# The rotary additions moved from GpSimd to VectorE in a cross-attention and feed-forward kernel

## The diff under test

VectorE does each addition itself, directly behind the two products; GpSimd's `rotate` and its calls are gone. VectorE waits for its own products, and from the third unit on for the transposes that free the buffer of `rot`.

```diff
@@ gpsimd
-            def rotate(r):
-                pool.wait_ge(rope_mul, r + 1)
-                if r >= 2:
-                    pool.wait_ge(tq_full, r)
-                nc.gpsimd.tensor_tensor(rot[:, r % 2], t1[:, r % 2], t2[:, r % 2], ALU.add).then_inc(rot_ok, 1)
-
@@
-            rotate(0)
-            rotate(1)
-            rotate(2)
             for s in range(NG):
                 softmax(s)
-                if s == 0:
-                    rotate(3)
-                if s + 2 < NG:
-                    rotate(NTH_ROPE["q", s + 2])
@@ vector, rope_products(r)
-                if r >= 2:
-                    dve.wait_ge(rot_ok, r - 1)
                 q = projected(*ROPES[r])[:]
                 tt(t1[:, r % 2].rearrange("p (h d) -> p h d", h=GH), q.rearrange("p (h d) -> p h d", h=GH), cos, ALU.mult)
 
                 tt(t2[:, r % 2].rearrange("p (h t d) -> p h t d", h=GH, t=2),
                    q.rearrange("p (h t d) -> p h t d", h=GH, t=2)[:, :, ::-1, :], sin, ALU.mult).then_inc(rope_mul, 1)
+                dve.wait_ge(rope_mul, r + 1)
+                if r >= 2:
+
+                    dve.wait_ge(tq_full, r)
+                tt(rot[:, r % 2], t1[:, r % 2], t2[:, r % 2], ALU.add).then_inc(rot_ok, 1)
```

## The computation

```python
q = (layernorm(x) @ Wq) ; k = ctx @ Wk ; v = ctx @ Wv     # 32 query heads, 8 key/value heads, D = 128
q = q * cos + rotate_half(q) * sin                        # rotary embedding, also of k
k = k * cos + rotate_half(k) * sin
attn = softmax(where(mask == 0, -1e9, q @ k.T / sqrt(D)))
x = x + (attn @ v) @ Wo
x = x + ffn(layernorm(x))                                 # low rank: U1, V1, silu(gate) * up, U2, V2
```

## The kernel as it stood

| | |
|---|---|
| time, median of 3 runs | 110.72 us (110.48 to 110.89) |
| the profiled execution, its own time | 110.16 us |
| its span, slowest core | 108.3 us |
| spans of the 8 cores | 106.6 to 108.3 us |
| TensorE busy | 100.1 us, 92% |
| VectorE busy | 75.0 us, 69% |
| ScalarE busy | 67.9 us, 63% |
| GpSimd busy | 28.6 us, 26% |
| `rot` additions on GpSimd | 10 of mean 1504 ns, 15.0 us |
| rotary products on VectorE (queries) | 16 of mean 681 ns, 10.2 us |
| low parts on VectorE | 33 of mean 1195 ns, 38.3 us |
| chain of waits, by engine | PE 62%, DMA 25%, SP queue 5%, ACT 2% |

### One profiled run, no edit

How to read it: one execution, slowest core, us unless ns; L and a number is a source line. 1 busy time by engine, 2 the same in 40 slices (tenths; PEclk the granted TensorE clock), 3 DMA queues, 4 the chain that set the end, 5 groups by cost and what they waited for, 6 DMA issues and landing times.

```text
span 108.3 us, 1580 instructions; the slowest of 8 cores (106.6 to 108.3 us)
## 1 busy us (share of the span) xinstructions
PE 100.1 (92%) x520; PEld 74.1 (68%) x520; DVE 75.0 (69%) x125; ACT 67.9 (63%) x154; POOL 28.6 (26%) x28
## 2 busy tenths in 40 slices
PE   6997699898979979999999999999999999999980
PEld 6961345375738656768877768679686779899950
DVE  0436028715996997999799999957985975736521
ACT  5206061329848299999887969788989170396510
POOL 3040004750198503407350406150402000040000
PEclk9999999999999999999999999999999999999999
DMA  3999999999999999998998868304999930000002
GB/s 64 268 280 216 312 342 377 326 336 330 354 339 354 333 351 318 357 324 312 303 293 272 230 290 221 166 6 133 265 294 312 356 103 0 0 6 3 0 0 97
DMA packets 6615, 25.02 MB, mean 231 GB/s; under 512 B 1104, under 2 KB 1584, under 8 KB 4432
## 3 DMA queue, kind: packets, MB, share of 16 engines
q1 hardware_dynamic: 6416, 24.80, 71.7%
q0 software_dynamic: 48, 0.13, 0.3%
q10 hardware_dynamic: 144, 0.00, 0.1%
HBM read 24.67 MB, written 0.26 MB: 230 GB/s over the span
## 4 chain that ended last, share of the span: by engine, by line
PE 62%; DMA 25%; SPq 5%; ACT 2%; issue 1%; DVE 1%; DVEq 0%; ACTq 0%
PE YB L585 19%; PE QB L585 18%; DMA raw<-wq_d 17%; DMA raw<-first_d 8%; PE SB L626 5%; PE OB L649 5%; SPq L219 5%; PE TQ L612 3%; PE OB L756 2%; PE QB L763 2%; ACT wh L287 1%; PE TP L636 1%; PE OB L675 1%; PE SB L741 1%; PE TQ L767 1%
## 5 line engine op out<-in xcount | busy, mean ns | idle before, releaser
L419 DVE TENSOR_TENSOR wl<-raw,wh 128x1024 fp32r<-128x1024 f32 (+1 forms) x33 | 38.3, 1195 | 3.9 <-ACT wh L287 3.9
L287 ACT ACTIVATE wh<-raw 128x1024 fp32r<-128x1024 f32 (+1 forms) x33 | 32.0, 1003 | 8.0 <-DMA raw<-wq_d 3.1
L253 POOL TENSOR_TENSOR rot<-t 128x512 f32<-128x512 f32 x10 | 15.0, 1504 | 13.6 <-DVE t L419 13.6
L263 POOL TENSOR_TENSOR probs<-probs,rinv 128x256 f32<-128x256 f32 x8 | 8.9, 1112 | 27.8 <-DVE rinv L509 27.8
L585 PE MATMUL YB<-wh,oh 128*128 128x512 f32 x28 | 12.1, 431 | 0.0
L419 DVE TENSOR_TENSOR t<-QB,rope 128x512 f32<-128x512 f32 x16 | 10.2, 681 | 1.6 <-PE QB L585 1.5
L356 ACT ACTIVATE probs<-sm,rmax 128x64 f32<-128x64 f32 x32 | 10.7, 341 | 0.7 <-DVE rmax L504 0.7
L585 PE MATMUL QB<-wh,xh 128*128 128x512 f32 x24 | 11.1, 463 | 0.0
L585 PE MATMUL YB<-wh,ol 128*128 128x512 f32 x28 | 11.1, 396 | 0.0
L585 PE MATMUL YB<-wl,oh 128*128 128x512 f32 x28 | 11.1, 395 | 0.0
L626 PEld LDWEIGHTS SB<-kT,qT 128*128 128x128 f32 x64 | 8.2, 191 | 2.1 <-ACT qT L287 1.2
(11 more groups left out here) (114 smaller groups left out, 167.1 us busy)
## 6 DMA issues: line engine op xcount, KB each, us to landing
raw<-wo_d SPq DMA_DIRECT2D x8, 1024.0 KB, 7.1
raw<-wq_d SPq DMA_DIRECT2D x6, 1024.0 KB, 14.5
raw<-first_d SPq DMA_DIRECT2D x16, 256.0 KB, 9.0
v<-v_d SPq DMA_DIRECT2D x1, 1376.0 KB, 12.0
raw<-wk_d SPq DMA_DIRECT2D x1, 1024.0 KB, 12.3
raw<-wv_d SPq DMA_DIRECT2D x1, 1024.0 KB, 16.7
u<-u_d SPq DMA_DIRECT2D x1, 640.0 KB, 11.2
cf<-ctxT_d SPq DMA_DIRECT2D x1, 256.0 KB, 3.2
```

The source lines that it names most:

```text
L253: nc.gpsimd.tensor_tensor(rot[:, r % 2], t1[:, r % 2], t2[:, r % 2], ALU.add).then_inc(rot_ok, 1)
L263: nc.gpsimd.tensor_tensor(columns(g), columns(g), per_row(rinv, g), ALU.mult).then_inc(sm_ok, 1)
L287: return nc.scalar.activation(dst, src, ACT.Copy)
L419: return nc.vector.tensor_tensor(o, a, b, op)
```

## Measured

Change in run time: +0.95%.

The changed kernel takes 112.03 us (median of 19 runs, 110.95 us the fastest) against 110.89 us for the kernel before in the same sessions. The ratio is 1.0095, 95% interval 1.0066 to 1.0124: slower by about 1.05 us. Medians here hold disturbed runs as well; the ratios leave them out.

The account below looks back on a forecast made before the run. From 42 us on TensorE was taken to bound the kernel, with VectorE almost as full. The 110.72 us base plus a 0.4 us stall at group 4's probabilities gave about 111.1 us, range 110.3 to 112.3.

Parts of the forecast that it names:

- three additions of 0.70 us, less 0.53 us of idle time: VectorE's queue ahead of query group 4's reciprocal: it moves about 1.5 us, to 66.1, and TensorE stalls 0.4 us.
- the early additions fall in the stage that is paced by weight transfers, and should cost nothing: Early additions moved to VectorE: hidden in the stage paced by weight transfers, cost nothing.
- TensorE did not wait for them in the late stages, so that gains little: Rotated rows come some 0.6 us earlier after the products; little gain, as TensorE had not waited for them late.
- No second stall at the last rotated rows: Last rotated rows ready near 74.2 us, against TensorE's 74.00 plus the 0.4 already lost: no further stall.
- The strongest way to the other side: GpSimd's additions slow VectorE through a shared SBUF path; without them, end near 110.0 us; faster by over 0.5% given 0.12.

## Afterwards

### Why the prediction was right in its direction and short in its size

The prediction was 111.1 us, a loss of 0.4 us, the range 110.3 to 112.3 us; measured was a loss of about 1.05 us. It got one stall right and missed another, and a later start of the first scores with it. The measured time lies in the range because the range was wide, and not because the sum held the right terms.

**The main cause.** Before the change VectorE was already busy 27.08 of the 28 us between 42 and 70 us, where TensorE was busy all 28, so additions put on it pile up as lag. The reciprocal of the softmax sums of query group 4 slipped by 1.58 us against TensorE, GpSimd's scaling behind it took 0.61 us, and TensorE stood 0.48 us in front of the probability transposes of that group. The interval between the scores of groups 5 and 6 grew from 7.21 to 7.92 us, which is 0.71 of the 1.08 us that the changed kernel loses between the scores of group 0 and those of group 7. With the additions of query groups 3 to 7 put back on GpSimd it was 7.21 us again, and the time was 1.0034 (0.9996 to 1.0072) of the kernel before instead of 1.0095 (1.0066 to 1.0124). The intervals of the two ratios overlap a little; the stage tells them apart on every core.

**That step was forecast well.** It was that three additions of 0.70 us, less 0.53 us of idle time, move this reciprocal by about 1.5 us and cost a stall of 0.4 us. Measured: 1.58 us, and 0.48 us of idle time; set against the scores, the transposes began 0.65 us later (1.48 us behind them instead of 0.83). The forecast of 0.4 us was a little small beside these 0.65 us: it took the time at which TensorE wanted the probabilities from the chain of waits, 66.56 us, while the timeline has the transposes start at 66.40 us. That three of the five additions carry it is read from their places in VectorE's queue; they were not put back one by one.

**The step that failed: "the early additions fall in the stage that is paced by weight transfers, and should cost nothing".** In this stage, between the scores of groups 0 and 2, TensorE stood 1.05 us for the probabilities of group 0 on every core. VectorE makes the products and the addition of query group 1 and of the second key unit ahead of group 0's reciprocal, and GpSimd's scaling then took 1.50 us. Before, the reciprocal came 1.95 us ahead of the next scores (30.67 against 32.62 us, core 3); after, 0.24 us behind them (33.20 against 32.96 us). With the additions of query group 1 and of the second key unit alone put back on GpSimd this stall was gone, and the two intervals took 15.99 us, against 16.41 us changed and 16.05 us before. The rows of core 3, VectorE and TensorE, first of the kernel before and then of the changed one:

```profile
30.67 0.17 DVE L509 RECIPROCAL rinv<-rsum 128x4 f32<-128x4 f32 x1
...
32.62 1.00 PE L626 MATMUL SB<-kT,qT 128*128 128x64 f32 x8
33.45 0.39 PE L636 MATMUL TP<-ident,probs 128*128 128x128 f32 x2
```

```profile
32.96 1.00 PE L616 MATMUL SB<-kT,qT 128*128 128x64 f32 x8
33.20 0.17 DVE L499 RECIPROCAL rinv<-rsum 128x4 f32<-128x4 f32 x1
...
35.01 0.44 PE L626 MATMUL TP<-ident,probs 128*128 128x128 f32 x2 [1.05 <-POOL probs L257]
```

On seven of the eight cores the transfers gave no shelter, for TensorE did not wait for any in this stage of the kernel before. On the eighth, core 0, the forecast holds in part: a late transfer had already cost it time there, and the change took only 0.32 us more between its first and last scores.

**The same step failed a second time, ahead of the first scores.** With the additions of the first key unit and of query group 0 on VectorE, TensorE waited for the low part behind them, 0.75 to 1.20 us on six of the eight cores of the changed kernel, and the first scores began at 26.36 instead of 25.34 us (medians of the cores). With these two additions alone put back on GpSimd they began at 25.30 us, and the span of the median core was 108.05 us, 1.00 us above the kernel before; the 1.08 us lost between the scores account for all of it. Three kernels that kept both additions on VectorE had 0.4 to 0.5 us in the same measure that nothing between the scores accounts for.

**The step on the gain, "TensorE did not wait for them in the late stages, so that gains little", was true of the late stages and silent on this one.** TensorE had waited 0.69 us for one rotated unit, and it no longer does: the interval between the scores of groups 0 and 1 fell from 7.54 to 6.80 us. Between the scores of groups 0 and 2 there is therefore a gain of 0.74 us and a loss of 1.10 us, net 0.36.

**No second stall at the last rotated rows: right.** On core 0 they were ready at about 75.5 us and transposed at 76.35 us, inside the chain of TensorE's own work.

**The strongest way to the other side, that VectorE's own instructions would get faster without GpSimd beside them: real, and too small.** The low parts fell from 38.3 to 37.3 us in all, and most of that is one instruction that had taken 2.31 us beside an addition of GpSimd and takes 1.22 us now. Against it stand 6.9 us of additions.

**One other order did not cure it.** With all additions on VectorE and the reciprocals of groups 0 and 4 moved ahead, the ratio was 1.0114 (1.0074 to 1.0153), no better. TensorE then waited 0.20 and 0.27 us for low parts (core 3), and GpSimd's scaling at group 4 took 1.50 instead of 0.61 us because a low part ran beside it. Once VectorE lags, moving one instruction up pushes another back. Whether a third order would do better was not tried.

**Open:** how much of the later start reaches the time. The time goes by the slowest core, and the starts of one kernel's cores lie over 1 us apart with the arrival of the first weights. With the first two additions on GpSimd the ratio was 1.0084 (1.0042 to 1.0127), not to be told apart from 1.0095, although the median core gained. That the 1.08 us lost between the scores equal the 1.05 us in time is thus not shown to be more than chance.

### What to carry to other kernels

Work taken from a slow engine that has time and given to a fast one that has none can lose, though it halves in length: here 1.50 us became 0.69 us and the kernel became 1% slower. Ask of each engine's queue what stands behind the inserted instruction, how far ahead of its reader the result comes (here the scaled probabilities were ready at 65.41 us and transposed at 66.40 us, so that 0.99 us of lag was free and 1.58 us was not), and add up the lag over all stages since the queue last sat idle. Do so in the early stages too, and read there, on every core, whether the paced engine waits for transfers at all before taking their slack as shelter.

### What the runs showed of the hardware

A GpSimd instruction on SBUF and a VectorE instruction with two SBUF inputs hold each other up. The scaling of 128x256 elements took 0.61 us beside VectorE's products from PSUM and 1.50 us beside its low parts, in two kernels in which only the order differs. The other way round, in the kernel before, one low part of 128x1024 took 2.31 us (longest of 33) while a GpSimd addition of 1.67 us ran; without the additions the longest is 1.23 us. The additions themselves took 2.19 us beside a whole low part (128x1024), 1.67 us where a half one (128x512) had just begun, and 1.27 to 1.30 us elsewhere. The rows of GpSimd's timeline before the change, core 0:

```profile
29.40 2.19 POOL L253 TENSOR_TENSOR rot<-t 128x512 f32<-128x512 f32 x1 [6.21 <-DVE t L419]
31.81 1.51 POOL L263 TENSOR_TENSOR probs<-probs,rinv 128x256 f32<-128x256 f32 x1 [0.23 <-DVE rinv L509]
33.28 1.28 POOL L253 TENSOR_TENSOR rot<-t 128x512 f32<-128x512 f32 x1
```

The Trainium skill, page GPSIMD Engine Reference, section Specifications, says that GpSimd shares its SBUF interfaces with VectorE and contends with VectorE instructions that have two SBUF inputs; the 0.61 and 1.50 us agree with it.
